# Four-layer graph network: adjacency and mask in halves, last block in halves, rows by one pass, new step order

## The chip, the cores and the metric

One Trainium2 chip, a program on 8 of its cores. Each core computes 2 of the 16 graphs and holds all weights; the cores don't talk to each other. The metric is the device time of the slowest core in microseconds.

## What is computed

Each graph has 512 nodes with 256 features and a symmetric 0/1 adjacency of 512 x 512 (int32). Four layers follow one another; each adds its result to x, from `h = relu(layernorm(x))`:

```python
# layer 0: one head, sum attention
hidden = h @ w;  e = leaky_relu(hidden @ a1 + (hidden @ a2).T, 0.1)
x = x + elu(softmax(where(adj, e, -1e9)) @ hidden)
# layer 1: 8 heads of 32, dot-product attention
x = x + relu(softmax(where(adj, q @ k.T / sqrt(32), -inf)) @ v) @ Wo
# layer 2: 8 heads of 32, sum attention
e = leaky_relu(s_i + s_j, 0.2);  x = x + elu(softmax(where(adj, e, -inf)) @ (h @ W))
# layer 3: 8 heads, dot-product attention with a gate
c = softmax(where(adj, q @ k.T / sqrt(32), -inf)) @ v
g = sigmoid(concat(c, h) @ Wg.T + bg);  x = x + g * h + (1 - g) * c
```

## The kernel before

**Steps.** The work is cut into 502 steps, written down in one string, `TABLE` (L65). A step is a kind, a block v and further numbers. The block v = 2 * layer + graph, so v = 0 and 1 are layer 0 of graphs 0 and 1, v = 2 and 3 layer 1, v = 4 and 5 layer 2, v = 6 and 7 layer 3. Each engine runs one fixed program: it takes the steps in the order of `TABLE` shifted by its own row of `DELAY` (L122, a number of places for each kind), through `engine_order` (L198). An engine does its part of a step, waits on semaphores for what it needs, and nothing overtakes within an engine. `MOVERS` (L109) says for each transposition whether ACT ("a") or DVE ("d") copies it out of PSUM, `EDGES` (L118) which engine makes the edge tile of a head in layer 2 (on ACT four ramps of 128x512, L675, and a minimum on DVE, L899; on DVE four operations, L905), `LEAKS` the same for layer 0's leaky relu.

**Kinds.** `stats` and `norm` are the layer norm (DVE, with a power on POOL); `ht` transposes the normalised rows (PE, copy by ACT). Layer 0: `w0` forms w @ (a1, a2) on PE and DVE copies it (L739); `s2` broadcasts one score vector, `v0` is the value product, `mask` turns the adjacency into 0 or -1e30 (DVE, L757), `e` makes a tile of 128x512 masked scores and its exponentials, `tr` transposes it, `pv0` multiplies by the values (L1104), `elu` and `elu2` finish. Layers 1 and 3: `qk` makes a product of 128x512 for four heads (L1059), split by ACT and DVE into a high and a low part (L627, L790); SP copies the parts with twelve DMAs into stacks of 96 rows (L491), so that `sc`, one matmul (L1089), gives a score tile; DVE adds the mask (L835), ACT takes the exponential (L699), `tr` (L1096) transposes, `pv` (L1123) multiplies by the values for a quarter of the block; `ri`, `rb`, `no` normalise by the row sums; `y` is layer 1's output product. Layer 2: `ad`, `wa` and `rows` (L1065, DVE L795 to L801) form s_i and s_j, `cols` turns them, `xp`, `xa`, `xb` split the weighted values into three bf16 parts, `maskt` transposes the mask, `bc` broadcasts a head's scores, `ms` are sums over all neighbours (L1174, copy by ACT L644), `pc` sums over a head's edges (L1193), and POOL combines both head by head (L588 to L595). `z2` divides. Layer 3's end: `cn` transposes c, `ga` and `gate` form the gate's product (L1165), ACT takes a tanh (L721), DVE two operations for each half (L949, L952), and SP stores a half of 256 KB (L501). In the last block `ga` is the part of the product that needs no second half of c.

**Buffers.** PSUM has 8 banks: three for scores (`pscore`, ring `SCORE_BANKS`), two for transpositions, one for the output (`pout`), two for the rest (`pmisc`, ring `MISC`, in the order of the steps). The adjacency of both graphs lies in the buffers of the transposed probabilities, `probs_t`.

**Loads.** SP issues x of graph 0 in two halves, the two small layer-0 weights, x of graph 1, the adjacency of graph 0 and of graph 1 (1 MB each, one DMA each, L450), then all other weights. Ahead of the first transposition, between `w0` and `ht`, PE runs small filler transpositions (L968).

## Time and profile before

| | |
|---|---|
| median of 3 runs | 318.73 us (318.59 to 319.55) |
| the profiled execution | 319.26 us |
| its span, slowest core | 317.5 us (others 316.6 to 317.4) |
| PE / PE weight load | 295.1 us (93%) / 226.7 us (71%) |
| DVE / ACT / POOL | 250.6 us (79%) / 226.3 us (71%) / 61.0 us (19%) |
| granted TensorE clock | 0.995 to 1.000 on all cores |
| DMA | 20.68 MB, 26.2% of 16 engines' span |

PE's busy time has modelled ends, since matmuls are pipelined, so it is read as occupied time and not as work at peak. The busy shares are means over stages with different limits, so the view by stages comes first. In a row of the timeline the first number is the start in us from the span's start, the second the duration, and the bracket at the end, where there is one, the idle time of the engine before it and what ended it. "<-issue" means that nothing the profile shows was waited for. A row may stand for several instructions in a run (x and a count).

### The profile page before, as it was taken

Reading aid. Unit: us, or ns where it says so; the run is one execution under the profiler, and the core shown is the slowest. Engines: PE = TensorE matmul, PEld = TensorE weight load, DVE = VectorE, ACT = ScalarE, POOL = GpSimd, SP = SyncE. Lnnn points to the kernel's source line nnn. Section 1 sums busy time; section 2 is a strip of 40 time slices with the busy share of each in tenths; the row PEclk is TensorE's granted clock in tenths of the full one; section 3 lists DMA queues with packets and bytes.
Section 4 is the critical chain, followed back from the end, with each engine's and each line's share of the span. In section 5 each row is a group of like instructions: output and inputs, shape, how many; then the busy total and the mean of one; then the engine's idle time right before and its main releaser. Section 6 shows DMA issues by size and latency. Waiting matters only on the chain.

```text
span 317.5 us, 7548 instructions; the slowest of 8 cores (316.6 to 317.5 us)
## 1 busy us (share of the span) xinstructions
PE 295.1 (93%) x2700; PEld 226.7 (71%) x2700; DVE 250.6 (79%) x626; ACT 226.3 (71%) x535; POOL 61.0 (19%) x112
## 2 busy tenths in 40 slices
PE   7999787999999999899979898999996999999993
PEld 7778556577777587799755677589865657878772
DVE  2699846999987977999994589888989658965735
ACT  1378343999997689946886298974898779897721
POOL 2200100320000115447610013516841000000000
PEclk9999999999999999999999999999999999999999
DMA  6990007163440271000000800053000261700001
GB/s 149 276 316 23 0 3 160 40 133 67 100 100 4 62 146 59 2 2 6 3 0 2 185 13 1 2 116 87 4 0 3 52 148 32 169 33 3 33 2 66
DMA packets 14890, 20.68 MB, mean 65 GB/s; under 512 B 2307, under 2 KB 7686, under 8 KB 14854
## 3 DMA queue, kind: packets, MB, share of 16 engines
q1 hardware_dynamic: 14854, 20.20, 26.2%
q8 instruction: 22, 0.36, 0.5%
q14 instruction: 14, 0.11, 0.1%
HBM read 6.56 MB, written 1.05 MB: 24 GB/s over the span
## 4 chain that ended last, share of the span: by engine, by line
PE 63%; ACT 7%; DVE 3%; POOL 3%; issue 2%; SPq 1%; DMA 1%; POOLq 0%; ACTq 0%; DVEq 0%
PE ptrans L1096 14%; PE pscore L1089 8%; PE pmisc L1059 8%; PE pout L1123 8%; PE ptrans L1193 5%; PE pmisc L1051 4%; PE pmisc L1174 4%; ACT probs L699 3%; PE pmisc L1165 2%; PE pmisc L1137 2%; PE pscore L1165 2%; PE pscore L1182 2%; ACT probs_t L708 2%; SPq L491 1%; PE pmisc L1020 1%
## 5 line engine op out<-in xcount | busy, mean ns | idle before, releaser
L699 ACT ACTIVATE probs<-probs,shift 128x512 f32<-128x512 f32 x128 | 91.5, 718 | 9.8 <-DVE shift L835 9.6
L835 DVE CUSTOM_DVE_ANT_0 probs<-pscore,mask 128x512 f32<-128x512 f32 x128 | 84.0, 686 | 16.0 <-issue 11.4
L1096 PE MATMUL ptrans<-ident,probs 128*128 128x128 f32 x544 | 78.4, 275 | 7.2 <-ACT probs_t L708 4.7
L1096 PEld LDWEIGHTS ptrans<-ident,probs 128*128 128x128 f32 x544 | 63.1, 140 | 26.9 <-issue 10.4
L708 ACT ACTIVATE probs_t<-ptrans 128x512 f32<-128x512 f32 x94 | 54.3, 594 | 11.0 <-PE ptrans L1096 10.0
L1089 PE MATMUL pscore<-stack 96*128 96x512 f32 x128 | 52.8, 465 | 1.3 <-DMA stack<-split 0.7
L533 POOL TENSOR_TENSOR rstd<-vare,power 128x4 f32<-128x4 f32 x8 | 8.1, 1014 | 126.6 <-DVE vare L780 126.6
L1123 PE MATMUL pout<-probs_t,val 128*32 128x256 f32 x512 | 30.7, 382 | 0.0
L905 DVE SCALAR_TENSOR_TENSOR edges<-pscore,steep_sj,edge_t 128x512 bf16<-128x512 f32 x40 | 27.0, 743 | 1.5 <-PE pscore L1182 1.0
L1089 PEld LDWEIGHTS pscore<-stack 96*128 96x128 f32 x128 | 22.2, 190 | 6.5 <-issue 2.8
L1193 PE MATMUL ptrans<-part,edges 128*128 128x66 bf16 x768 | 25.7, 193 | 0.4 <-ACT part L665 0.4
L426 DVE COPY probs_t<-ptrans 128x512 f32<-128x512 f32 x34 | 23.3, 686 | 3.5 <-PE ptrans L1096 3.2
L1193 PEld LDWEIGHTS ptrans<-part,edges 128*128 128x128 bf16 x768 | 24.6, 97 | 1.8 <-issue 1.0
L699 ACT ACTIVATION_READ_ACCUMULATOR probs<-probs,shift 128x1 f32 x128 | 25.0, 195 | 0.0
L1123 PEld LDWEIGHTS pout<-probs_t,val 128*32 128x32 f32 x512 | 15.1, 109 | 11.8 <-issue 2.4
L790 DVE TENSOR_TENSOR split<-pmisc,split 128x512 fp32r<-128x512 f32 x16 | 11.0, 690 | 10.7 <-ACT split L627 10.4
L1104 PE MATMUL pmisc<-val,vx 128*128 128x256 f32 x64 | 15.3, 384 | 4.4 <-DVE split L790 1.6
L1104 PEld LDWEIGHTS pmisc<-val,vx 128*128 128x128 f32 x64 | 11.6, 189 | 6.9 <-issue 2.5
L627 ACT ACTIVATE split<-pmisc 128x512 fp32r<-128x512 f32 x16 | 9.5, 594 | 8.9 <-PE pmisc L1059 8.9
L612 ACT ACTIVATE ht<-pmisc 128x512 f32<-128x512 f32 x16 | 9.1, 597 | 9.3 <-PE pmisc L1020 9.3
L772 DVE BATCH_NORM_STATS2 bn<-x 128x6 f32<-128x256 f32 x32 | 11.4, 414 | 5.3 <-DMA x<-in_x 5.3
L665 ACT ACTIVATE part<-ptrans 128x264 f32<-128x264 f32 x16 | 6.3, 394 | 12.6 <-PE ptrans L1193 12.6
(139 smaller groups left out, 484.3 us busy)
## 6 DMA issues: line engine op xcount, KB each, us to landing
stack<-split SPq DMA_DIRECT2D x96, 128.0 KB, 2.4
probs_t<-in_adj SPq DMA_DIRECT2D x2, 1024.0 KB, 12.9
x<-in_x SPq DMA_DIRECT2D x4, 256.0 KB, 5.2
result<-hn SPq DMA_DIRECT2D x4, 256.0 KB, 2.2
w_v<-in_wv SPq DMA_DIRECT2D x2, 256.0 KB, 8.6
w_qk<-in_wg SPq DMA_DIRECT2D x1, 512.0 KB, 4.6
ot<-in_w0t SPq DMA_DIRECT2D x1, 256.0 KB, 3.9
w_s<-in_w SPq DMA_DIRECT2D x1, 256.0 KB, 6.4
```

The source lines that it names most:

```text
L426: return copy(dst, bank[:, :].rearrange("p (c q) -> p c q", c=NT))
L699: sc.activation(buf[:, :], buf[:, :], ACT.Exp, scale=-1.0, bias=shift[g][:, step[2]:step[2] + 1], accum_out=sums[g][:, b, t, head:head + 1 ...
L708: move_probs_t(act, step, lambda o, i: sc.activation(o, i, ACT.Copy))\
L835: vec.tensor_tensor_reduce(out=probs[turn(step, SCORES) % RING][:, :], in0=pscore[turn(step, SCORE_BANKS) % 3][:, :], in1=mask[g][:, t, :] ...
L905: ins = vec.scalar_tensor_tensor(out=dst[:, t, :], in0=row[:, :], scalar=steep_sj[g][:, t, h:h + 1], in1=edge_t[g][:, t, :], op0=ALU.is_lt ...
L1051: last = mm(bank[:, D * k:D * k + D], hts[:, c, P * t:P * t + P], wv[:, c, :], start=c == 0, stop=c == DC - 1)
L1059: last = mm(bank[:, :], wp[:, c, P * b:P * b + P], hts[:, c, :], start=c == 0, stop=c == DC - 1)
L1089: mm(score_bank(step)[:, :], stack[b][:, 0, head, P * t:P * t + P], stack[b][:, 1, head, :], start=True, stop=True).then_inc(S["scores_mad ...
L1096: last = nc.tensor.transpose(dst[:, P * c:P * c + P], src[:, P * c:P * c + P], ident[:, :])
L1104: last = mm(bank[:, 0:D], src[:, c, :], val[g][:, c, 0:D], start=c == 0, stop=c == NT - 1)
L1123: last = mm(pout[32 * head:32 * head + 32, 2 * P * half:2 * P * (half + 1)], val[g][:, c, col:col + DK], src[:, head, c, :], start=c == 0, ...
L1193: last = mm(dst[:, 2 * XW * t:2 * XW * (t + 1)], src[:, c, P * t:P * t + P], part3[k][:, c, h, :], start=n == 0, stop=n == 3 * NT - 1)
```

## The change

**Adjacency and mask.** The adjacency of each graph is loaded by two DMAs of 512 KB, each with its semaphore, and the step mask is split into mask:g.0 and mask:g.1, one DVE operation of 128x1024 each. e:t needs only the half t // 2; `maskt` and the first use of `probs_t` wait for the second half.

**Rows.** The operand of `rows` is 104 columns wide instead of 40: columns 0 to 7 hold s_j, 32 to 39 minus s_i, and 64 to 71 and 96 to 103 s_j again, so that one maximum over 40 partitions and one subtraction over 40 replace four operations. `ad` has 16 small operations instead of 8, and the signs in `cols` are turned.

**Last block.** no:7.1 and cn:7.1 are replaced by nh:7.0, nh:7.1 (normalisation of half of the columns) and ch:7.0, ch:7.1 (two transpositions each). pv:7.3 writes to a score bank instead of `pout`. The last gate, gate:7.1, is done tile by tile: two tanh, two pairs of DVE operations, two stores of 128 KB.

**Order.** `TABLE`, `MOVERS`, `EDGES` and `DELAY` are new throughout; there are 506 steps. What comes out for the engines in the stretches that are spoken of below:

```
DVE, start
 before  stats:0 norm:0 w0 stats:1 norm:1 mask:0 e:0.0 e:0.1 mask:1 e:0.2 e:0.3 pv0:0.0 pv0:0.1 e:1.0 e:1.1 elu:0.0 pv0:0.2 pv0:0.3
         e:1.2 elu2:0.0 elu:0.1 tr:1.0 elu2:0.1 stats:2 pv0:1.0 tr:1.1 pv0:1.1 pv0:1.2 norm:2 tr:1.2 e:1.3 qk:2.0.0 elu:1.0 qk:2.0.1
 after   stats:0 w0 norm:0 stats:1 mask:0.0 norm:1 mask:0.1 e:0.0 e:0.1 mask:1.0 e:0.2 e:0.3 pv0:0.0 e:1.0 pv0:0.1 e:1.1 elu:0.0 tr:0.2
         mask:1.1 pv0:0.2 elu2:0.0 pv0:0.3 e:1.2 elu:0.1 tr:1.0 elu2:0.1 stats:2 pv0:1.0 pv0:1.1 pv0:1.2 tr:1.2 norm:2 e:1.3 qk:2.0.0
PE, end of layer 0
 before  v0:1.3 tr:1.0 tr:1.1 pv0:1.0 pv0:1.1 tr:1.2 pv0:1.2 ht:2.0 ht:2.1 qk:2.0.0 qk:2.0.1 tr:1.3 pv0:1.3 vp:2.0 vp:2.1 sc:2.0 sc:2.1
 after   v0:1.3 tr:1.0 tr:1.1 pv0:1.0 tr:1.2 pv0:1.1 pv0:1.2 ht:2.0 ht:2.1 qk:2.0.0 qk:2.0.1 tr:1.3 pv0:1.3 vp:2.0 wa sc:2.0 sc:2.1 vp:2.1
DVE, layer 2 to layer 3 of graph 0
 before  sc:3.28 z2:4 no:3.0 elu:4.0 elu:4.1 sc:3.29 elu2:4.0 elu2:4.1 stats:6 sc:3.30 sc:3.31 norm:6 tr:3.30 ri:3.1 qk:6.0.0
 after   sc:3.28 sc:3.29 z2:4 elu:4.0 elu:4.1 elu2:4.0 elu2:4.1 stats:6 no:3.0 sc:3.30 sc:3.31 norm:6 maskt:1.1 ri:3.1 tr:3.30 qk:6.0.0
ACT, ahead of the sums ms of graph 1
 before  tr:6.8 xa:5.0 xa:5.1 xa:5.2 xb:5.0 xa:5.3 xb:5.1 sc:6.13 xb:5.2 qk:6.1.0 tr:6.10 xb:5.3 qk:6.1.1 tr:6.11 sc:6.14 sc:6.15 tr:6.12
         ms:5.0 bc:5.2 ms:5.1 ms:5.2 pc:5.0 ms:5.3
 after   xa:5.0 xa:5.1 xa:5.2 xb:5.0 xa:5.3 xb:5.1 sc:6.13 xb:5.2 qk:6.1.0 qk:6.1.1 xb:5.3 bc:5.0 sc:6.14 sc:6.15
         ms:5.0 bc:5.2 ms:5.1 pc:5.0 ms:5.2 ms:5.3
PE, end
 before  pv:7.2 pv:7.3 ga:7.1 cn:7.1 gate:7.0 gate:7.1
 after   pv:7.2 pv:7.3 ch:7.0 gate:7.0 ga:7.1 ch:7.1 gate:7.1
```

The diff, cut to its core:

```diff
 MOVERS = {
-    0: "aaaa",
-    1: "dddd",
-    2: "aaaddaaadaaaadadddaaaddadaddaaaa",
-    3: "adaaadaaaadadaaddaadaaaaaaaaaada",
-    6: "aaaadaaaadaaaadaaaaaaaaaaadadaad",
-    7: "daaadadaaaaaaaaaadadaadaaadaadaa",
+    0: "aada",
+    1: "dadd",
+    2: "aaaadaaadaaaaddddaadadadaaadaaad",
+    3: "aaaaaadaaadaaaaaadaaaaaaaaaaaada",
+    6: "aaddaaaadddaaadaaaaaaaaaadddadda",
+    7: "daaaaadaaadddaddaaaddaaaaaddaaaa",
 }
 
-EDGES = {4: "daadddda", 5: "ddaddada"}
+EDGES = {4: "ddaaddad", 5: "adadddda"}
...
+SCORE_BANKS = sorted(users("sc", "bc", "ga") + [("pv", 7, 3)], key=PLACE.get)
...
-                sp.dma_start(adj[g].rearrange("p (t n) -> p t n", t=NT),
-                             adj_in[g, :, :].rearrange("(t p) n -> p t n", p=P)).then_inc(adj_loaded[g], 16)
+                for j in range(2):
+                    sp.dma_start(adj[g].rearrange("p (t n) -> p t n", t=NT)[:, 2 * j:2 * j + 2, :],
+                                 adj_in[g, 2 * P * j:2 * P * (j + 1), :].rearrange("(t p) n -> p t n", p=P))\
+                        .then_inc(adj_loaded[g][j], 16)
...
+                if step == LAST:
+                    for k in range(2):
+                        t = 2 * step[2] + k
+                        sp.wait_ge(S["tile_ready"], portion("tile_ready", step, k, 2))
+                        sp.dma_start(out[g, P * t:P * t + P, :], hn[g][:, t, :]).then_inc(out_stored, 16)
+                    return
...
+                    if step == LAST:
+
+                        act.wait_ge(S["gate_made"], done("gate_made", step))
+                        for k in range(2):
+                            sc.activation(tanh[g][step[2]][:, k, :], bank[:, D * k:D * k + D], ACT.Tanh, scale=0.5)\
+                                .then_inc(S["tile_tanh"], 1)
...
-                        for o, first in ((1, h), (0, 32 + h)):
-                            ins = vec.tensor_copy(flat[rows_h, first:first + 45:44], a_cols[rows_h, :, o])
+                        for first in (h, 64 + h, 96 + h):
+                            vec.tensor_copy(flat[rows_h, first:first + 109:108], a_cols[rows_h, :, 1])
+                        ins = vec.tensor_scalar(flat[rows_h, 32 + h:141 + h:108], a_cols[rows_h, :, 0], -1.0, None,
+                                                op0=ALU.mult)
...
-                    dve.wait_ge(adj_loaded[g], 16)
-                    vec.tensor_scalar(mask[g][:, :, :].rearrange("p t n -> p (t n)"), adj[g], 0.0, MASKED,
-                                      op0=ALU.is_equal, op1=ALU.mult).then_inc(S["mask_ready"], 1)
+                    j = step[2]
+                    dve.wait_ge(adj_loaded[g][j], 16)
+                    half = slice(2 * N * j, 2 * N * (j + 1))
+                    vec.tensor_scalar(mask[g][:, :, :].rearrange("p t n -> p (t n)")[:, half], adj[g][:, half], 0.0,
+                                      MASKED, op0=ALU.is_equal, op1=ALU.mult).then_inc(S["mask_ready"], 1)
...
-                    vec.tensor_reduce(top[0:8, 12:13], bank[0:8, :], axis=AX_X, op=ALU.max)
-                    vec.tensor_reduce(top[32:40, 12:13], bank[0:8, :], axis=AX_X, op=ALU.max).then_inc(link_dve, 1)
+                    vec.tensor_reduce(top[0:40, 12:13], bank[64:104, :], axis=AX_X, op=ALU.max).then_inc(link_dve, 1)
                     dve.wait_ge(link_dve, w.next_link())
-                    vec.tensor_scalar(rows[g][0:8, :], bank[0:8, :], top[0:8, 12:13], None,
-                                      op0=ALU.subtract).then_inc(link_dve, 1)
-                    dve.wait_ge(link_dve, w.next_link())
-                    vec.tensor_scalar(rows[g][32:40, :], bank[32:40, :], top[32:40, 12:13], None,
-                                      op0=ALU.add).then_inc(S["rows_ready"], 1)
+                    vec.tensor_scalar(rows[g][0:40, :], bank[0:40, :], top[0:40, 12:13], None,
+                                      op0=ALU.subtract).then_inc(S["rows_ready"], 1)
                 if kind == "e":
...
+                if kind == "nh":
+
+                    half = step[2]
+                    dve.wait_ge(S["out_made"], done("out_made", ("pv", v, 2 + half)))
+                    dve.wait_ge(S["rb_ready"], done("rb_ready", ("rb", v, 1)))
+                    dve.wait_ge(S["gate_made"], done("gate_made", before(step, "gate")))
+                    src = pscore[turn(("pv", v, 3), SCORE_BANKS) % 3] if half == 1 else pout
+                    cols_h = slice(2 * P * half, 2 * P * (half + 1))
+                    vec.tensor_tensor(ot[:, 1, cols_h], src[:, cols_h], rb[:, cols_h], ALU.mult)\
+                        .then_inc(S["oth_ready"], 1)
...
+                if kind == "ch":
+
+                    dve.wait_ge(S["ch_made"], done("ch_made", step))
+                    half = slice(2 * step[2], 2 * step[2] + 2)
+                    c = bank[:, :].rearrange("p (t d) -> p t d", t=NT)[:, half, :]
+                    vec.scalar_tensor_tensor(out=hn[g][:, half, P:D], in0=hn[g][:, half, P:D], scalar=0.0, in1=c,
+                                             op0=ALU.max, op1=ALU.subtract)
+                    vec.tensor_tensor(x[g][:, half, P:D], c, x[g][:, half, P:D], ALU.add).then_inc(S["ch_used"], 1)
...
+                    for k in range(2 if step == LAST else 1):
+
+                        if step == LAST:
+                            dve.wait_ge(S["tile_tanh"], portion("tile_tanh", step, k, 2))
+                            half, th, ready = slice(2 * j + k, 2 * j + k + 1), tanh[g][j][:, k:k + 1, :], "tile_ready"
+                        else:
+                            dve.wait_ge(S["tanh_ready"], done("tanh_ready", step))
+                            half, th, ready = slice(2 * j, 2 * j + 2), tanh[g][j], "y_ready"
+                        vec.scalar_tensor_tensor(out=hn[g][:, half, :], in0=th, scalar=1.0, in1=hn[g][:, half, :],
+                                                 op0=ALU.add, op1=ALU.mult).then_inc(link_dve, 1)
+                        dve.wait_ge(link_dve, w.next_link())
+                        vec.scalar_tensor_tensor(out=hn[g][:, half, :], in0=hn[g][:, half, :], scalar=0.5,
+                                                 in1=x[g][:, half, :], op0=ALU.mult, op1=ALU.add)\
+                            .then_inc(S[ready], 1)
...
+                    bank = score_bank(step) if (v, quarter) == (7, 3) else pout
```

## Rows read from the trace of the kernel before

**Rows 1.** Busy time by stage: from:to, length, PE, PEld, DVE, ACT, POOL, clock, DMA
```profile
34.00:55.00 21.00, 17.03 (x74) 12.53 (x75) 13.15 (x43) 6.86 (x14) 1.01 (x1) 1.00 0.25 56
55.00:128.00 73.00, 71.78 (x531) 52.15 (x530) 64.45 (x171) 65.19 (x163) 12.52 (x20) 1.00 0.35 79
128.00:169.00 41.00, 37.78 (x624) 32.22 (x624) 39.16 (x84) 30.50 (x71) 17.93 (x35) 1.00 0.01 3
...
232.00:246.00 14.00, 10.73 (x97) 8.07 (x96) 12.80 (x37) 12.36 (x27) 3.47 (x7) 1.00 0.01 2
246.00:300.00 54.00, 53.30 (x387) 39.42 (x386) 38.92 (x99) 44.97 (x110) 0.00 (x0) 1.00 0.30 69
```

**Rows 2.** Timeline of the first 18 us: start, duration, engine, line, operation
```profile
7.71 0.95 PE L1003 MATMUL pmisc<-a,ot 128*128 128x2 f32 x8
7.99 1.59 DVE L785 TENSOR_SCALAR hn<-x,mv,rstd 128x256 f32<-128x256 f32 x4 [1.25 <-POOL rstd L533]
...
11.22 0.75 DVE L772 BATCH_NORM_STATS2 bn<-x 128x6 f32<-128x256 f32 x2 [0.58 <-DMA x<-in_x]
...
15.59 1.23 DVE L757 TENSOR_SCALAR mask<-probs_t 128x2048 bf16<-128x2048 int32 x1 [0.27 <-DMA probs_t<-in_adj]
...
17.00 0.69 DVE L811 CUSTOM_DVE_ANT_0 probs<-ez,mask 128x512 f32<-128x512 f32 x1 [0.18 <-DVE mask L757]
```

**Rows 3.** View of the adjacency's loads (L450), then of the stores (L501)
```profile
DMA to landing us min/median/max: 11.2/12.9/14.5
...
DMA to landing us min/median/max: 2.1/2.2/2.3
```

**Rows 4.** Groups by line and shape: count, busy us, mean ns, idle before
```profile
L708 ACT ACTIVATE probs_t<-ptrans 128x512 f32<-128x512 f32 x94 | 54.3, 594 | 11.0 <-PE ptrans L1096 10.0
...
L675 ACT ACTIVATE edges<-pscore,steep_sj 128x512 bf16<-128x512 f32 x24 | 14.5, 695 | 0.4
...
L785 DVE TENSOR_SCALAR hn<-x,mv,rstd 128x256 f32<-128x256 f32 x32 | 11.2, 415 | 2.9 <-POOL rstd L533 2.9
```

**Rows 5.** Timeline from the end of layer 0 to the first score
```profile
36.41 0.67 DVE L415 COPY vx<-ptrans 128x512 f32<-128x512 f32 x1
...
37.19 1.97 PE L1104 MATMUL pmisc<-val,vx 128*128 128x256 f32 x8 [1.33 <-issue]
...
42.22 0.60 PE L1020 MATMUL pmisc<-ident,hn 128*128 128x128 f32 x4
...
48.08 7.67 SPq L491 DMA_DIRECT2D stack<-split  x12
...
54.40 1.03 PE L1089 MATMUL pscore<-stack 96*128 96x512 f32 x3
```

**Rows 6.** Timeline of DVE at the rows of graph 0, layer 2
```profile
111.46 0.68 DVE L795 TENSOR_REDUCE small<-pmisc 8x1 f32<-8x512 f32 x1 [0.70 <-PE pmisc L1065]
...
112.87 0.74 DVE L798 TENSOR_SCALAR ez<-pmisc,small 8x512 f32<-8x512 f32 x1
```

**Rows 7.** Timeline of DVE between layers 2 and 3 of graph 0
```profile
158.73 0.68 DVE L863 SCALAR_TENSOR_TENSOR ot<-pout,rb 128x512 f32<-128x512 f32 x1
...
163.06 1.40 DVE L772 BATCH_NORM_STATS2 bn<-x 128x6 f32<-128x256 f32 x4
```

**Rows 8.** Timeline of ACT's last ms copies, both graphs, and of POOL's first head
```profile
138.22 0.39 ACT L644 ACTIVATE vx<-pmisc 128x264 f32<-128x264 f32 x1 [1.02 <-PE pmisc L1174]
...
215.73 0.39 ACT L644 ACTIVATE vx<-pmisc 128x264 f32<-128x264 f32 x1 [1.02 <-PE pmisc L1174]
...
216.26 0.45 POOL L588 TENSOR_TENSOR diff<-vx,part 128x132 f32<-128x132 f32 x1 [8.38 <-issue]
```

**Rows 9.** Timeline of the end
```profile
312.37 0.60 ACT L721 ACTIVATE ez<-pscore 128x512 f32<-128x512 f32 x1 [0.27 <-PE pscore L1165]
...
313.48 0.69 DVE L949 SCALAR_TENSOR_TENSOR hn<-ez,hn 128x512 f32<-128x512 f32 x1
314.19 0.69 DVE L952 SCALAR_TENSOR_TENSOR hn<-hn,x 128x512 f32<-128x512 f32 x1
```

131 lines of the change are left out of this document (71 added, 60 removed), and 32 rows, old and new, of the table DELAY.

## The prediction

> **What bounds the kernel now.** I read the view by stages first [rows 1]. From 55 to 128 us PE is busy 71.8 of 73 us, and from 246 to 300 us 53.3 of 54: there the end moves only if TensorE gets less work. A count of PE's steps in both orders, each at its length in the trace, gives the same sum (a transposition 0.44 us, a quarter of pv 1.86, and so on, 275 us with and without the change), so nothing is won in the dense stretches. What can be won is PE's idle time: 4.0 us of the 21 between 34 and 55 us, 3.2 of 41 between 128 and 169, 3.3 of 14 between 232 and 246, and the 5 us behind PE's last matmul. Then I read the instructions in order of time in those stretches, for what ended each wait, and the costs by line and shape.
>
> The profiled execution took 319.26 us (span 317.5 and 1.8 around it); the median of the three runs is 318.73, so 0.5 us goes off at the end. After 55 us no input or weight load is waited for, so a gain won ahead of 55 us moves all that follows by the same amount, unless the new order loses it again.
>
> **The head, part one: mask in halves.** Today DVE's mask of graph 0 starts at 15.59 us, as its 1 MB lands (issue to landing 11.2 us for the first adjacency, 14.5 for the second), and the first step e starts at 17.00 [rows 2]. Loads land one after the other: x of graph 1 at 11.2, the adjacencies at 15.5 and 19.3, about 4 us per MB [rows 2, 3], so the halves should land near 13.4, 15.5, 17.4 and 19.3. DVE's new order is stats:0, w0, norm:0, stats:1, mask:0.0, norm:1, mask:0.1, e:0.0, e:0.1, mask:1.0, e:0.2. The small copy w0 now stands ahead of norm:0 and waits for PE's w0 matmuls, which end near 8.66 [rows 2]; norm:0 starts at 8.9 and not 8.0, and the broadcast of s2, which also stands behind one v0 more, is ready 1.6 us later, near 15.2. That is covered by the wait for the adjacency: mask:0.1 runs at 15.5 to 16.2, and e:0.0 starts at 16.3, 0.7 us earlier. mask:1.0 then takes 0.6 us ahead of e:0.2 instead of 1.2, so e:0.2 starts 1.1 to 1.2 us earlier. Without the cover (the half landing at 13.4 or earlier would not help, as e stands behind the second half) the w0 wait would cost its 0.9 us.
>
> All of this is used up before stats:2. DVE is full there, and its new order puts a transposition copy (tr:0.2, 0.68 us) and mask:1.1 (0.6 us) ahead of stats:2: 1.3 us added against 1.2 won. I put stats:2 where it is, bounds -1.2 and +0.5.
>
> The Trainium skill, VectorE: DVE Perf Modes, section on the fixed extra latency per instruction of operations with a source in SBUF, says that a large tile pays this once and small tiles each time, and advises at least 512 elements. That speaks against the halves of 256 columns in the last block. The trace has a normalisation of 256 columns at 415 ns [rows 4], and by the rule (an estimate from its formula) an f32 half would be 0.42 us against 0.69 whole, a pair costing 0.16 more. I reach 0.42 from the row alone, so the sum is the same.
>
> **The head, part two: the order round layer 1's start.** Here is the largest term. Today tr:1.1 is copied by DVE behind stats:2, at 36.41 us, and pv0:1.1 starts at 37.19 after PE idled 1.33 us; pv0:1.2 idles 0.83 more, and ht:2.0 starts at 42.22 although its input was normalised at 39.0 [rows 5]. In the new order ACT copies tr:1.1 (movers "dadd"), at about 33.5, PE puts tr:1.2 ahead of pv0:1.1, and DVE copies tr:1.2 ahead of norm:2. By the same lengths: pv0:1.0 34.2 to 36.0, tr:1.2 to 36.5, pv0:1.1 to 38.2, pv0:1.2 to 40.0, ht:2.0 at 40.1. So ht, the q and k products, and SP's twelve copies into the stacks start 2.1 us earlier (today at 48.08) [rows 5]. The first score is at 54.40, right behind the v product; in the new order it stands ahead of vp:2.1, with wa's 0.8 us moved there from 64 us into idle time of PE. SP's twelve issues of 0.64 us set the pace of the score heads, so the gain past this point is that of the first issue: **-2.1**, with bounds of -0.7 (only the e gain) and -3.0 (wa's time comes on top). The sixteen small operations of ad instead of eight (148 to 164 ns each, pitch 0.12) add 1.0 us on DVE ahead of elu2:1.0, while PE computes pv0:1.3 and vp:2.0; if that cover went, it would cost the 1.0.
>
> **Third layer's rows.** Four DVE operations, 0.68, 0.68, 0.74 and 0.74 us [rows 6], become two, 0.68 and 0.74: 1.4 us less on DVE, twice. Their widths on partitions grow (8 to 40), with the same 512 columns. On PE the wider stationary operand (104 columns for 40) moves the same 512 columns. For graph 0 (111 us) PE is dense and other steps lie ready: 0. For graph 1 PE idles 0.8 us near 189. I take **-0.2** in all, bounds 0 and -1.4.
>
> **Transition from layer 2 to 3, graph 0.** Today DVE does z2, then no:3.0 (158.73 us, 0.6), elu, elu, sc:3.29, elu2, and stats:6 at 163.06 [rows 7]. New: sc:3.29 ahead of z2 and no:3.0 behind stats:6. Two operations of 0.6 us leave the path z2 to stats to norm to ht:6, which PE waits for (its 3.2 idle us between 128 and 169 [rows 1]): **-1.0**, bounds 0 and -1.9. The mask transposition maskt:1.1 (0.7 us on DVE) is moved in behind norm:6, into 2.6 us in which DVE waited for split: nothing, or 0.7 if that cover goes. Ahead of it four copies of graph 1's layer 1 (tr:3.12, 3.15, 3.16, 3.19) go from DVE to ACT, whose copies cost 0.59 us each [rows 4], and ACT is full from 121 to 130 us. Three stand ahead of the sums ms:4, whose last copy starts POOL's chain of heads. ACT idles 2 us among the ms copies, so not all of it counts: **+0.5**, bounds 0 and +1.6.
>
> **Transition of graph 1 (200 to 246 us).** For v=6 eleven copies lie on DVE instead of six, which takes 2 to 3 us from ACT, where PE waited for ACT copies. The order z2:5 to norm:7 is unchanged. POOL's chain of heads starts at 216.26 us, right behind ACT's last ms copy at 215.73 [rows 8], and runs without a gap of over 0.4 us to 234.95. On ACT one edge ramp (four of 0.70 us [rows 4], bc:5.0) now stands ahead of ms:5.0, and four copies, 2.2 us, are gone from there: about even. I take **-0.5**, bounds -1.6 and +2.4. Waits on the other queues: POOL keeps its step order, and SP keeps its order, with two more loads at the start (0.5 us of issue each, behind which only weights stand that are used after 43 us).
>
> **The last block.** Today the last matmul ends at 312.3, tanh at 312.97, then DVE is still at gate:7.0 and does the last pair at 313.48 and 314.19, ending 314.88; the store lands 2.2 us after issue [rows 3, 9]. New: half of no, the transposition and gate:7.0 run while PE computes ga:7.1. PE's total behind pv:7.3 is the same 5.3 us (ga 3.2, transpositions 0.45, gates 1.75). Then two tanh of 0.4, and four DVE halves of 0.42: 312.8 to 314.4. The last store leaves 0.5 us earlier with 128 KB: **-0.5**, bounds 0 and -1.0. The first of the two stores lies beside the second half's work.
>
> The Trainium skill, DMA: Bandwidth & Descriptors, section on the anatomy of one DMA, puts about 2.0 us of each transfer down as fixed. This trace agrees with 2.1 to 2.3 us for 256 KB; so half the bytes bring little. By the page's fit (an estimate) it would be 0.3 us.
>
> **Sum:** -2.1 -0.2 -1.0 +0.5 -0.5 -0.5 = **-3.8 us**. 319.26 - 3.8 = 315.5 for the profiled execution, 318.73 - 3.8 = **314.9 us** for the median.
>
> **The rivals.** *The order holds more than I walked.* 506 steps are sorted anew on four engines, and my walk covers four stretches; if the terms come at their far ends (-3.0, -1.4, -1.9, -1.0), the sum is -7.3: 311.4 us. For it: 27 us in which PE isn't computing by that count; against: the dense stretches. Chance 0.15.
> *Only the local edits tell.* The stack copies and heads take up the 2.1 us, and the transitions give back what they win, as each fixed order waits somewhere else: -0.2 -0.5 = 318.0 us, no change. For it: what DVE won with e was used up before stats:2. Chance 0.15.
> *ACT becomes last where the sums ms start POOL's heads.* It has one ramp more ahead of ms:5.0 (2.4 us) and three copies more ahead of ms:4.0 (1.6 us). It decides if ACT's last ms copies come later, relative to ht:4 and ht:5, than today's 138.2 and 215.7, as POOL is gapless behind them up to z2 [rows 8]. With the head's and the tail's gains but without the transitions' this is 318.73 - 2.1 - 0.5 + 4.0 = 320.1 us. For it: ACT 9.8 of 10 us busy from 120 to 130; against: ACT idle half of 210 to 220. Chance 0.15.
> My forecast has 0.55.
>
> **Numbers.** A measurement of this kernel tells 0.3% (1 us) from no change. The forecast case alone spans 312.5 to 317.3. From the cases: faster by over 0.3% 0.70, within it 0.15, slower 0.15. The range must leave out no more than 0.2: it goes from 311.5 to 319.3, with the far end of the gains, the unchanged case and the lower part of the slower one.
>
> **What would show it.** In the changed profile: e:0.0 near 16.3 us and not 17.0; ht:2.0 near 40.1, SP's first stack copy near 46.0 and the first score between 51 and 52.5; two DVE operations in place of four at the rows; stats:6 3 to 3.5 us earlier than 163.06; the last ms copies on ACT 1.5 to 3 us ahead of 138.2 and 215.7; from PE's last matmul to the end 4.7 us instead of 5.2. The prediction is wrong if POOL's heads start no earlier than today (the ACT rival), if PE's idle time has grown in 55 to 128, or if the head's gain is found at 55 us and gone at 128.

## The result, and the profile after

| | before | after |
|---|---|---|
| median time | 319.10 us (318.59 to 319.55, 4 runs) | 314.02 us (313.50 to 315.07, 4 runs) |
| span of the slowest core | 317.5 us | 312.1 us (others 311.0 to 311.9) |
| PE / DVE / ACT busy | 295.1 / 250.6 / 226.3 us | 294.4 / 249.2 / 224.2 us |

The ratio is 0.9842, 95% interval 0.9828 to 0.9856: 5.0 us faster, against 3.8 forecast. PE's busy time is 0.7 us less, so what went is in the main PE's waiting. View by stages of the changed kernel, core 5, the stages cut where the same work now lies (columns as in [rows 1]):

```profile
34.00:53.00 19.00, 16.60 (x80) 12.57 (x79) 13.75 (x52) 8.31 (x18) 1.01 (x1) 1.00 0.21 46
53.00:125.50 72.50, 71.56 (x531) 53.37 (x530) 61.93 (x167) 65.88 (x165) 12.36 (x20) 1.00 0.38 84
125.50:164.50 39.00, 36.86 (x622) 31.34 (x621) 36.50 (x80) 31.23 (x72) 17.95 (x35) 1.00 0.01 3
227.00:241.00 14.00, 11.17 (x114) 8.20 (x111) 13.07 (x39) 12.23 (x29) 4.24 (x9) 1.00 0.01 2
241.00:295.00 54.00, 53.69 (x393) 40.15 (x392) 43.41 (x110) 42.73 (x105) 0.00 (x0) 1.00 0.30 69
```

PE's idle time, length less busy, is 2.4 us in the first stage (4.0 in [rows 1]), 0.9 in the second (1.2), 2.1 in the third (3.2), 2.8 in the fourth (3.3) and 0.3 in the last (0.7).

**The head.** Timeline of the first 20 us, DVE alone (start, duration, engine, line, operation; the bracket is the idle time before it):

```profile
9.13 0.17 DVE L762 COPY w_s<-pmisc 128x4 f32<-128x4 f32 x1 [2.14 <-PE pmisc L1054]
9.21 1.37 DVE L812 TENSOR_SCALAR hn<-x,mv,rstd 128x256 f32<-128x256 f32 x4
12.53 0.69 DVE L784 TENSOR_SCALAR mask<-probs_t 128x1024 bf16<-128x1024 int32 x1
...
15.43 0.69 DVE L784 TENSOR_SCALAR mask<-probs_t 128x1024 bf16<-128x1024 int32 x1
16.03 0.68 DVE L834 CUSTOM_DVE_ANT_0 probs<-ez,mask 128x512 f32<-128x512 f32 x1
...
19.15 0.69 DVE L784 TENSOR_SCALAR mask<-probs_t 128x1024 bf16<-128x1024 int32 x1
```

e:0.0 starts at 16.03 and not 17.00 [rows 2]; a half mask takes 0.69 us, so a pair costs 0.15 us more than the whole one of 1.23. Norm:0 is 1.2 us later: it stands behind w0, for which DVE waited 2.14 us. Next the timeline from the end of layer 0 to the first score, to be laid beside [rows 5]:

```profile
33.38 0.43 DVE L957 TENSOR_SCALAR ez<-hn 128x512 f32<-128x512 f32 x1 [1.08 <-ACT hn L721]
...
35.11 1.97 PE L1155 MATMUL pmisc<-val,vx 128*128 128x256 f32 x8 [0.59 <-issue]
35.53 1.40 DVE L799 BATCH_NORM_STATS2 bn<-x 128x6 f32<-128x256 f32 x4
36.92 0.60 PE L1147 MATMUL ptrans<-ident,probs 128*128 128x128 f32 x4
37.35 3.62 PE L1155 MATMUL pmisc<-val,vx 128*128 128x256 f32 x16
...
40.81 0.60 PE L1071 MATMUL pmisc<-ident,hn 128*128 128x128 f32 x4
...
46.67 8.58 SPq L501 DMA_DIRECT2D stack<-split  x12
...
47.92 1.97 PE L1155 MATMUL pmisc<-val,vx 128*128 128x256 f32 x8 [1.62 <-DVE split L817]
...
52.26 0.70 PE L1140 MATMUL pscore<-stack 96*128 96x512 f32 x2
```

The waits of 1.33 and 0.83 us ahead of pv0:1.1 and pv0:1.2 are gone: both run as one row of 3.62 us behind tr:1.2. Ht:2.0 (L1071) starts 1.4 us earlier than in [rows 5], the stack copies 1.4, the first score 2.1. SP's twelve issues take 8.6 us here and took 7.7 before, so the last of them ends only 0.5 us earlier.

**The rows of layer 2, graph 0.** Timeline, DVE and PE, to be laid beside [rows 6]:

```profile
109.62 0.69 DVE L822 TENSOR_REDUCE small<-pmisc 40x1 f32<-40x512 f32 x1 [0.65 <-PE pmisc L1116]
110.35 0.74 DVE L824 TENSOR_SCALAR ez<-pmisc,small 40x512 f32<-40x512 f32 x1
...
111.70 0.44 PE L1122 MATMUL pmisc<-ident,ez 40*128 40x40 f32 x4
```

**The transitions and the end.** Timeline rows of the last copy of ms on ACT and POOL's first head (graph 0, then graph 1), and stats:6 between them, to be laid beside [rows 7, 8]; then the end, beside [rows 9]:

```profile
135.06 0.86 ACT L660 ACTIVATE vx<-pmisc 128x264 f32<-128x264 f32 x2
136.07 0.76 POOL L604 TENSOR_TENSOR diff<-vx,part 128x132 f32<-128x132 f32 x1 [8.46 <-ACT vx L660]
...
159.14 1.40 DVE L799 BATCH_NORM_STATS2 bn<-x 128x6 f32<-128x256 f32 x4
...
211.73 0.39 ACT L660 ACTIVATE vx<-pmisc 128x264 f32<-128x264 f32 x1 [1.02 <-PE pmisc L1235]
212.25 0.44 POOL L604 TENSOR_TENSOR diff<-vx,part 128x132 f32<-128x132 f32 x1 [8.79 <-issue]
...
306.68 1.03 PE L1226 MATMUL pscore<-w_qk,ot 128*128 128x256 f32 x4
...
307.74 0.66 ACT L740 ACTIVATE ez<-pscore 128x256 f32<-128x256 f32 x2 [3.59 <-PE pscore L1226]
308.26 0.43 DVE L1000 SCALAR_TENSOR_TENSOR hn<-ez,hn 128x256 f32<-128x256 f32 x1 [0.62 <-ACT ez L740]
...
309.51 0.42 DVE L1003 SCALAR_TENSOR_TENSOR hn<-hn,x 128x256 f32<-128x256 f32 x1
```

Stats:6 is 3.9 us earlier than 163.06. The last ms copies start at 135.5 (the second of the pair) and 211.7, against 138.2 and 215.7. The last matmul ends at 307.71; from there to the end are 4.4 us, against 5.2. The last store's 128 KB take 1.8 us from issue to landing (2.2 for 256 KB):

```profile
result<-hn SPq DMA_DIRECT2D x3, 256.0 KB, 2.2
...
result<-hn SPq DMA_DIRECT2D x2, 128.0 KB, 1.8
```

### The profile page after: what moved, and what is told of

The parts are those of the page before. It is cut to its first block, busy times and chain, and to the rows that moved or that the text cites. A ratio compares the mean times of both kernels' runs of the same rounds, so it can differ in the third digit from the quotient of the medians.

```text
span 312.1 us, 7564 instructions; the slowest of 8 cores (311.0 to 312.1 us)
## 1 busy us (share of the span) xinstructions
PE 294.4 (94%) x2700; PEld 227.9 (73%) x2700; DVE 249.2 (80%) x640; ACT 224.2 (72%) x533; POOL 60.3 (19%) x112
## 4 chain that ended last, share of the span: by engine, by line
PE 75%; DVE 7%; ACT 5%; issue 5%; POOL 5%; SPq 2%; DMA 1%; DVEq 0%; POOLq 0%; ACTq 0%
PE ptrans L1147 14%; PE pmisc L1110 8%; PE pscore L1140 7%; PE pout L1175 6%; PE pmisc L1155 5%; PE ptrans L1254 4%; PE pmisc L1102 4%; PE pmisc L1235 4%; PE pout L1019 3%; PE pmisc L1071 3%; PE pscore L1226 2%; PE pmisc L1226 2%; PE pmisc L1084 2%; PE pmisc L1189 2%; PE pscore L1243 2%
## 5 line engine op out<-in xcount | busy, mean ns | idle before, releaser
L724 ACT ACTIVATE probs_t<-ptrans 128x512 f32<-128x512 f32 x91 | 52.1, 592 | 9.2 <-PE ptrans L1147 8.4
L1140 PE MATMUL pscore<-stack 96*128 96x512 f32 x128 | 52.5, 463 | 1.0 <-DVE shift L858 0.7
L434 DVE COPY probs_t<-ptrans 128x512 f32<-128x512 f32 x37 | 25.0, 686 | 9.1 <-PE ptrans L1147 9.1
L1175 PE MATMUL pout<-probs_t,val 128*32 128x256 f32 x480 | 29.0, 382 | 0.2 <-DVE ot L886 0.2
L1175 PEld LDWEIGHTS pout<-probs_t,val 128*32 128x32 f32 x480 | 14.4, 109 | 11.2 <-issue 3.4
L691 ACT ACTIVATE edges<-pscore,steep_sj 128x512 bf16<-128x512 f32 x24 | 14.6, 700 | 1.0 <-PE pscore L1243 0.6
L1110 PE MATMUL pmisc<-ht,w_qk 128*128 128x512 f32 x32 | 15.0, 594 | 0.0
```

Source lines behind the costliest of these rows:

```text
L434: return copy(dst, bank[:, :].rearrange("p (c q) -> p c q", c=NT))
L691: ins = sc.activation(dst[:, t, :], pscore[turn(step, SCORE_BANKS) % 3][:, :], ACT.Relu, scale=-1.0, bias=steep_sj[g][:, t, h:h + 1])
L724: move_probs_t(act, step, lambda o, i: sc.activation(o, i, ACT.Copy))\
L1110: last = mm(bank[:, :], wp[:, c, P * b:P * b + P], hts[:, c, :], start=c == 0, stop=c == DC - 1)
L1140: mm(score_bank(step)[:, :], stack[b][:, 0, head, P * t:P * t + P], stack[b][:, 1, head, :], start=True, stop=True).then_inc(S["scores_mad ...
L1175: last = mm(bank[32 * head:32 * head + 32, 2 * P * half:2 * P * (half + 1)], val[g][:, c, col:col + DK], src[:, head, c, :], start=c == 0, ...
```

## The experiments

**How they are read.** For each kernel I found PE's steps in the trace of each core and took the start of a step as the median over the 8 cores. The table has that start less the one of the kernel before, in us (the first row: the start itself). A gain made in a stretch is the difference of two columns.

```
               tr:0.0  ht:2.0  ht:4.0  ms:4.3  ht:6.0  ms:5.3  ht:7.0  cn:6.1     end
before          20.79   42.07  107.74  136.47  167.51  213.76  244.50  272.39  317.16
after           -1.56   -1.61   -1.96   -2.92   -3.47   -3.98   -4.49   -4.87   -5.54
edits_alone     -0.19   -0.22   -0.21   -0.46   -0.45   -0.69   -0.67   -1.22   -1.89
order_alone     -1.43   -0.52   -1.13   -1.00   -1.54   -1.38   -1.87   -2.43   -2.39
head_new        -1.21   -1.26   -1.33   -1.59   -1.58   -1.79   -1.78   -1.95   -2.68
undo_rows       -1.30   -1.27   -1.88   -1.75   -2.31   -2.13   -2.64   -3.37   -4.01
rows_latecols   -1.70   -1.69   -2.32   -2.42   -2.98   -2.80   -3.32   -4.06   -4.72
undo_mask       -1.57   -0.66   -1.15   -2.11   -2.66   -3.08   -3.58   -4.32   -4.99
mover1          -1.40   -0.32   -0.60   -1.57   -2.12   -2.69   -3.20   -3.81   -4.49
norm_back       -1.23   -1.29   -1.63   -2.59   +1.80   +1.29   +0.78   +0.05   -0.63
norm_only       -1.59   -1.64   -1.97   -2.93   -3.33   -3.68   -4.18   -4.78   -5.52
norm_back_act   -1.33   -1.39   -1.75   -2.72   -2.91   -3.12   -3.64   -4.21   -4.91
act_back        -1.92   -1.98   -2.32   -2.02   -2.03   -1.50   -1.94   -2.61   -3.31
w0_cols         -1.92   -1.94   -2.27   -3.22   -3.77   -4.27   -4.78   -5.47   -6.21
```

Five of these kernels (after, the three norm kernels, act_back) have the same program up to ht:4.0 and yet differ there by 0.7 us, all of it present at tr:0.0: the arrival of the inputs varies from execution to execution (on core 3 of act_back, the latest of all, the last part of x landed at 12.7 us, against 10.4 in its median core). So I read differences within a row, from ht:4.0 on, and medians of times only beside them.

How far such a difference can be trusted shows in the cores of one kernel. From ht:2.0 to ht:4.0 the eight cores of before take 65.65 to 65.69 us and those of the changed kernel 65.30 to 65.34; from ht:4.0 to ms:4.3 they take 28.73 to 28.74 and 27.77 to 27.79; from ms:5.3 to ht:7.0, 30.74 to 30.78 and 30.21 to 30.26. There 0.1 us is a difference. From ht:6.0 to ms:5.3 single cores are up to 0.3 us off the median. From ht:7.0 to cn:6.1 it is otherwise: some cores take 27.1 us and others 27.5 to 28.1. In the changed kernel the longer ones are five of eight, in before six, in undo_mask none. Where I looked, a longer core waited for a stack copy (core 2 of the changed kernel 0.7 us, core 0 of before 0.9) and a shorter one didn't. Waits of core 2 of the changed kernel from 240 to 268 us:

```profile
PEld pscore L1140 <- DMA stack<-split: 0.7, 1, 0.7
```

So the 0.4 us that the table has in this stretch for the changed kernel, and the 0.6 to 0.7 for most of the others, aren't gains of a program: the shortest cores take 27.06 us in before and 27.14 in the changed kernel.

### 1. The edits alone, the order alone

edits_alone has all local edits in the order of before, order_alone the new order with none of the edits:

```diff
# edits_alone: TABLE, MOVERS, EDGES and DELAY of before
- lk:0.0 mask:0 ... mask:1 ...
+ lk:0.0 mask:0.0 mask:0.1 ... mask:1.0 mask:1.1 ...
- pv:7.3 tr:7.31 no:7.1 ga:7.1 cn:7.1 gate:7.0 gate:7.1
+ tr:7.31 nh:7.0 pv:7.3 ch:7.0 gate:7.0 nh:7.1 ga:7.1 ch:7.1 gate:7.1
# order_alone: the new plan; one mask step a graph, 40 columns and four operations for the rows,
# no:7.1 and cn:7.1 and whole stores in the last block
```

> The four edits (adjacency and mask in halves, rows by one pass, last block in halves) in the order, movers, edge makers and delays of the kernel before. Theory A (nearly all comes from the order): mask 0 to -0.3, rows -0.2, last block -0.5 to -0.6, so 318.3 us, 0.8 below the kernel before (319.1). Theory B (the shorter rows pass stands on the path from layer 2's rows to POOL's heads, once for each graph, up to 1.4 us each): 316.5 us or less. Place to look: ht:4 to the last ms copy 1 us shorter only under B.

Measured: 318.28 us, ratio 0.9953 (0.9931 to 0.9975). The time is the 318.3 expected for edits that bring little in the old order; by the ratio the gain is 1.5 us and not 0.8. From ht:4.0 to ms:4.3 it is 0.25 us, far from theory B.

> The new order, movers, edge makers and delays, but with one DMA and one mask operation for each graph (at the places of mask:0.1 and mask:1.0), four DVE operations at the rows, and the whole last block as before. Theory A: 319.1 - 5.1 + 0.8 = 314.8 us. Theory B: what the edits carry is missing here: 316.5 us or more.

Measured: 317.54 us, ratio 0.9927 (0.9897 to 0.9956), and not 314.8. Edits -1.5 us, order -2.3, both -5.0 by the ratios: 1.2 us exist only where both are there. The intervals of the first two are 0.7 and 0.9 us wide to either side, so the times alone don't show this; the table does, with 1.9, 2.4 and 5.5 at the end. The table says where: at ht:2.0 the order alone has gained 0.5 us and the changed kernel 1.6; between ht:4.0 and ms:4.3 the order alone loses 0.1 and the changed kernel gains 1.0. It also says what needs no partner. The last block's gain comes with the edit in either order: from cn:6.1 to the end edits_alone gains 0.67 us and order_alone nothing. The gains from ms:4.3 to ht:6.0 (0.55) and from ms:5.3 to ht:7.0 (0.5) are the order's: order_alone has both whole and edits_alone neither.

### 2. The new head, the rest of the order as before

```diff
+ ORDER: steps of the new TABLE up to vp:2.1, then the old one
+ DELAY and MOVERS of the new plan for these steps only; all local edits stay
```

> The four edits, the new order up to the second v product of layer 1, graph 0 (about the first 53 us), and the old order from there. Theory A: the head's gain (1.4 us at ht:2.0, 2.1 at the first score in the changed kernel's profile) moves all behind it: 318.3 - 1.8 = 316.5 us. Rival C: the old order behind it was made for the old arrival times and takes the gain up: 318 us, with the gain there at the first score and gone by ht:4.

Measured: 316.76 us, ratio 0.9906 (0.9876 to 0.9936), as expected if the head's gain lasts. It does. The kernel to compare with is edits_alone, which has the same edits: against it head_new has 1.1 us at ht:4.0 and 1.1 at ht:7.0, while PE is dense for most of the 137 us between.

### 3. Which part of the head

```diff
# undo_mask
- mask:0.0 ... mask:0.1, mask:1.0 ... mask:1.1     # two loads, two operations a graph
+ mask:0 (where mask:0.1 stood), mask:1 (where mask:1.0 stood)
# mover1
-    1: "dadd",
+    1: "dddd",
```

> The changed kernel with the adjacency of a graph again as one load and its mask as one DVE operation (1.23 us), at the places of the second half of graph 0 and the first half of graph 1 in the new order. Theory A, halves and order need each other: order_alone, which has no halves, starts ht:2.0 only 0.5 us earlier than the kernel before, the changed kernel 1.6 us earlier; so here ht:2.0 starts 1.1 us later than in the changed kernel and the time is 314.0 + 1.1 = 315.1 us. Rival B, order_alone lost the 1.1 us through its rows or its last block and not through the mask: DVE stands full ahead of stats:2 anyway and ht:2.0 moves by under 0.3 us, 314.0 to 314.3 us.

Measured: 314.97 us, ratio 0.9857 (0.9838 to 0.9875). Ht:2.0 is 1.0 us later than in the changed kernel, ht:4.0 0.8: theory A. Tr:0.0 starts at the same time in both; from there to ht:2.0 the cores take 22.0 to 22.3 us here and 21.2 to 21.4 in the changed kernel. The timeline of DVE shows the whole mask and e:0.0, which stands 0.7 us later than in the changed kernel:

```profile
15.31 1.22 DVE L780 TENSOR_SCALAR mask<-probs_t 128x2048 bf16<-128x2048 int32 x1
16.71 0.69 DVE L830 CUSTOM_DVE_ANT_0 probs<-ez,mask 128x512 f32<-128x512 f32 x1 [0.18 <-DVE mask L780]
```

In the old order the halves gained no more than 0.2 us at ht:4.0 (edits_alone), which the arrival of the inputs can make alone, and nothing between tr:0.0 and ht:2.0 (21.24 us in both). There mask:1.1 stood right behind mask:1.0, ahead of e:0.2; only the new order puts it nine places on in DVE's queue, so that graph 1's mask costs e:0.2 0.69 us instead of 1.4. That this is the reason is read from the orders; no run puts mask:1.1 back there alone.

> The changed kernel with one thing put back: the transposition copy tr:1.1 goes by DVE again (behind stats:2) and not by ACT. Theory A, the prediction's head step (PE waited 1.33 and 0.83 us for this copy): pv0:1.1 and ht:2.0 start 1.3 to 2.0 us later, the gain is found at every later step, and the time is 315.3 to 316.0 us. Rival B, it is PE's new order (tr:1.2 ahead of pv0:1.1) that fills the wait, and who copies matters little: ht:2.0 later by 0.4 us or less, time 314.0 to 314.4 us.

Measured: 316.46 us, ratio 0.9902 (0.9878 to 0.9927). With the common start taken off, ht:2.0 is 1.1 us later and ht:4.0 1.2, somewhat less than theory A's 1.3 to 2.0 and far from B's 0.4. The wait is back, ahead of pv0:1.1 in PE's timeline, though tr:1.2 is still ahead of it:

```profile
38.46 3.69 PE L1155 MATMUL pmisc<-val,vx 128*128 128x256 f32 x16 [0.89 <-issue]
```

The time of this profiled execution, 316.0 us, is above what the table gives, since core 0 got its inputs 1.4 us later than the median core and the slowest core is the time.

### 4. The rows

```diff
# undo_rows (L822 to L824 of the changed kernel)
- one maximum over 40 partitions, one subtraction over 40
+ four operations over 8 partitions each; 40 columns; ad of eight operations
# rows_latecols: undo_rows, and
+ PE takes cols:4 behind sc:3.14 and cols:5 behind sc:6.10; ACT takes them one place later
```

> The changed kernel with four DVE operations at the rows and the narrow operand, all else as changed. Theory A: 0.2 slower than the changed kernel, 314.2 us. Theory B: 1 to 2.8 us slower, 315 to 316.8 us.

Measured: 315.63 us, ratio 0.9871 (0.9836 to 0.9906); ht:4.0 to ms:4.3 loses 0.13 us where the changed kernel gains 0.96, so 1.1 us hang on graph 0's rows. From ht:6.0 to ms:5.3, where graph 1's rows lie, it takes 46.43 us and the changed kernel 45.70: 0.7 more, of which 0.3 is PE's wait at cols:5 and 0.4 one for ACT's copy behind it. Against these 1.8 us stands a cost of the edit: from ht:2.0 to ht:4.0 the changed kernel takes 65.30 us and undo_rows 65.06. PE stands there 0.52 and not 0.27 us for a transposition copy of DVE, at 63.4 us; that the eight further operations of ad, which lie ahead in DVE's queue, are the reason is likely and not shown. So the edit is worth 1.5 us. Timeline of PE in undo_rows at cols:4:

```profile
112.60 0.41 PE L1124 MATMUL pmisc<-ident,ez 40*128 40x40 f32 x4 [0.72 <-DVE ez L826]
```

PE stands 0.72 us for DVE's last row operation; in the changed kernel it didn't wait. The forecast of no cost at graph 0 ("PE is dense and other steps lie ready") read the density of the old order. In that order tr:3.7, sc:3.12, vp:4.0, tr:3.8, sc:3.13 and sc:3.14 lay between rows:4 and cols:4 on PE; the new one leaves vp:4.0, sc:3.12 and sc:3.13, and what lies ready behind cols can't overtake.

> undo_rows (four DVE operations for the third layer's rows, 315.63 us) in which PE takes cols:4 and cols:5 later, behind the next scores (sc:3.14 and sc:6.10), as in the order before, and ACT reads them one place later. Theory A, what undoing the rows costs in the new order is PE standing in order at cols until DVE has done the rows: with other scores put ahead of cols the wait is filled, about 0.8 us come back, and the time is 314.7 to 315.0 us. Rival B, it is the 1.4 us of DVE itself, twice, that push all that follows on DVE: moving cols brings nothing, 315.5 us or more.

Measured: 314.82 us, ratio 0.9869 (0.9846 to 0.9892). The time lies in A's range, but the trace doesn't bear out A's size: from ht:4.0 to the end this kernel gains 2.40 us, undo_rows 2.13, so moving cols brought 0.27, and the rest of the 0.8 is the earlier start (by the ratios, 0.9869 and 0.9871, the two are the same). View by stages of PE, DVE and others from 110 to 116 us, core 5: changed kernel, undo_rows, rows_latecols, each from its own view:

```profile
110.00:116.00 6.00, 6.00 (x35) 4.97 (x34) 3.79 (x11) 4.70 (x17) 0.98 (x2) 1.00 0.72 159
```

```profile
110.00:116.00 6.00, 5.28 (x29) 4.25 (x28) 4.29 (x10) 3.62 (x15) 0.12 (x1) 1.00 0.79 169
```

```profile
110.00:116.00 6.00, 5.51 (x32) 4.51 (x31) 4.48 (x12) 4.07 (x16) 1.10 (x2) 1.00 0.81 192
```

PE idles 0, 0.72 and 0.49 us there. The wait at cols shrank by 0.23 us, the one score that was put ahead, and at graph 1 nothing came back. So the in-order wait at cols is one mechanism, shown with its place; the other part, DVE 1.4 us later with its next scores, fits what B says. The two weren't taken apart further.

### 5. The transition from layer 2 to layer 3

```diff
# all three: rb:3.0 behind sc:3.28 on PE and ACT, no:3.0 behind z2:4 on DVE
# norm_back and norm_back_act also
+ shift("dve", sc:3.29, behind elu:4.1)
# norm_back_act also
+ shift("act", sc:3.29, behind tr:3.25)
```

> The changed kernel with DVE's order between layers 2 and 3 of graph 0 as before: no:3.0 right behind z2:4 and sc:3.29 behind the two elu steps, so two operations of 0.6 and 0.7 us lie again ahead of stats:6 (rb:3.0 is issued earlier on PE and ACT so that no:3.0 can run). Theory A, the prediction's step: stats:6 and ht:6.0 start 0.6 to 1.3 us later, time 314.6 to 315.3 us. Rival B, PE is held there by other things (transposition copies on ACT): ht:6.0 within 0.3 us, time 313.9 to 314.3 us.

Measured: 318.53 us, ratio 0.9977 (0.9964 to 0.9989), beyond both theories: from ms:4.3 to ht:6.0 it loses 4.4 us. Timeline of its core 0:

```profile
158.83 0.68 DVE L870 CUSTOM_DVE_ANT_0 probs<-pscore,mask 128x512 f32<-128x512 f32 x1
159.56 0.72 ACT L727 ACTIVATE probs<-probs,shift 128x512 f32<-128x512 f32 x1 [2.82 <-DVE shift L870]
...
161.52 1.08 PE L1159 MATMUL ptrans<-ident,probs 128*128 128x128 f32 x4 [4.01 <-ACT probs_t L736]
```

And its view by stages there (the figure behind POOL's count is the granted clock as a share of 2.4 GHz):

```profile
160.00:162.00 2.00, 0.48 (x3) 0.51 (x4) 0.76 (x2) 2.00 (x6) 0.00 (x0) 0.72 0.00 0
162.00:164.00 2.00, 2.00 (x13) 1.84 (x12) 1.93 (x5) 0.98 (x2) 0.00 (x0) 0.50 0.00 0
```

I had moved sc:3.29 on DVE and left it first on ACT, ahead of elu:4.0 and the transposition copies. ACT waited 2.82 us for DVE, PE 4.01 for ACT's copy, and then PE ran at the lower level, 1.2 GHz, until 167.7 us: four transposition matmuls took 1.08 us there against 0.60 to 0.66 elsewhere.

> The changed kernel with no:3.0 alone (0.69 us) put back ahead of elu:4.0 on DVE, sc:3.29 left where the new order has it. norm_back, with both moved, took 318.5 us and not the 314.6 to 315.3 I expected: its trace shows ACT, whose order still had sc:3.29 first, waiting 2.82 us for DVE's shift, PE standing 4.01 us for ACT's copy, and PE's clock at 0.50 from 162 to 166 us. Theory A, that loss is ACT's in-order wait behind the one delayed score and the clock drop that came of it: with no:3.0 alone stats:6 is 0.6 us later, ht:6.0 0.3 to 0.8 us later than in the changed kernel, 314.3 to 314.9 us. Rival B, any operation ahead of stats:6 lets PE run dry and the clock fall: 316.5 us or more.

Measured: 314.89 us, ratio 0.9859 (0.9831 to 0.9887). The time is A's, but the cores say something else. From ms:4.3 to ht:6.0 six of them take 30.34 to 30.38 us, 0.1 less than in the changed kernel (30.47 to 30.52), and lose 0.2 by ms:5.3: no:3.0 ahead of stats:6, together with rb:3.0 that had to move with it, costs next to nothing at ht:6.0, and not A's 0.3 to 0.8. The other two, cores 1 and 5, take 32.00 and 31.53, and in them the clock fell. PE's row ahead of it in core 5, then the view by stages of the stretch in core 5 and in core 0, one of the six (core 1 is as core 5):

```profile
157.69 0.63 PE L1158 MATMUL ptrans<-ident,probs 128*128 128x128 f32 x4 [1.17 <-ACT probs_t L735]
```

```profile
158.36:161.76 3.40, 3.40 (x19) 2.80 (x17) 3.20 (x12) 1.32 (x4) 0.40 (x1) 0.50 0.00 0
```

```profile
158.30:161.70 3.40, 3.06 (x30) 2.47 (x32) 3.20 (x13) 2.24 (x5) 0.00 (x0) 1.00 0.00 0
```

So B, which expected 316.5 us or more from this, is out as a time and came true as a mechanism in two cores of eight, and core 1 is the slowest of this execution.

> norm_back with ACT's order put back as well: its sc:3.29 stands behind elu:4.1 and the copies tr:3.24 and tr:3.25 again, as in the kernel before. Theory A (in-order wait on ACT): the 2.82 us of waiting go, the clock holds, and what is left is the price of the two DVE operations ahead of stats:6, 0.6 to 1.3 us at ht:6.0: 314.6 to 315.3 us. Rival B (any operation ahead of stats:6 is enough): it stays at 317.5 to 318.5 us.

Measured: 314.65 us, ratio 0.9848 (0.9824 to 0.9872). The 2.82 us of waiting on ACT and the drop of the clock are gone, so they came from ACT's order, as A says. What the two DVE operations cost is 0.35 us at ht:6.0, taken from ht:4.0 on (-1.16 against -1.51), less than A's 0.6 to 1.3. All eight cores agree (30.84 to 30.87 us from ms:4.3 to ht:6.0), and norm_only differs from this kernel only in the place of sc:3.29: its six undisturbed cores take 30.34 to 30.38 us. So the loss comes with the score, and not with norm.

### 6. ACT or DVE

```diff
-    3: "aaaaaadaaadaaaaaadaaaaaaaaaaaada",
+    3: "aaaaaadaaadadaadddadaaaaaaaaaada",
- EDGES = {4: "ddaaddad", 5: "adadddda"}
+ EDGES = {4: "ddaaddad", 5: "ddadddda"}
```

> The changed kernel with ACT relieved as before: tr:3.12, 3.15, 3.16 and 3.19 (graph 0) copied by DVE again, and the edge ramp bc:5.0 (graph 1) on DVE again. The prediction put the copies ahead of the sums ms:4 on ACT at +0.5 us, bounds 0 and +1.6. Theory A, they cost what was predicted: with them back on DVE the sums ms:4.3 and POOL's heads come 0.3 to 0.6 us earlier than in the changed kernel, and about that is left of it at the end, 313.4 to 313.8 us. Rival B, DVE is the tighter engine in both places: ms:4.3 is 0.3 to 1.0 us later, 314.4 to 315.3 us. Graph 1 by itself (ms:5.0 relative to ms:4.3) moves by under 0.4 us under A.

Measured: 317.35 us, ratio 0.9927 (0.9898 to 0.9956); core 3 got its inputs 2.7 us later than the median core, so the table is the better measure. From ht:4.0 to ms:4.3 it loses 0.30 us where the changed kernel gains 0.96: the copies on DVE cost 1.3 us, the opposite of theory A and beyond B's 1.0. From ms:4.3 to ht:6.0 it gains nothing where the changed kernel gains 0.55, with a wait of PE of 0.78 us for a copy of DVE at 149.9 us. In graph 1 the ramp on DVE costs another 1.0 between ht:6.0 and ms:5.3 (+0.53 against -0.51). Timeline of PE, core 5: the copy in act_back and the same row in the changed kernel, then graph 1 in act_back:

```profile
124.22 0.63 PE L1147 MATMUL ptrans<-ident,probs 128*128 128x128 f32 x4 [1.36 <-DVE probs_t L434]
...
124.05 0.63 PE L1147 MATMUL ptrans<-ident,probs 128*128 128x128 f32 x4 [0.41 <-ACT probs_t L724]
...
208.83 1.64 PE L1254 MATMUL ptrans<-part,edges 128*128 128x66 bf16 x48 [0.90 <-DVE edges L938]
```

PE waits for DVE's copy and DVE's edge tile. In the changed kernel ACT is busy 6.00 of 6 us from 124 to 130 and DVE 5.13, and ACT is still the better place. This kernel isn't the old division of the work, though: tr:3.17 and bc:5.5, which ACT made before, stay on DVE, so DVE has one copy and one edge tile more than in the kernel before. What is shown is the price of handing these back in the new order.

### 7. A try to beat the changed kernel

```diff
+ shift("dve", w0:0, behind norm:0)
+ cols:4 and cols:5 one score later on PE, as in rows_latecols
```

> A try to beat the changed kernel: w0 stands behind norm:0 on DVE again (in the changed kernel DVE waited 2.14 us for it and norm:0 started at 9.21 us), and cols:4 and cols:5 stand one score later on PE (PE waited 0.36 us there), ACT reading them one place later. Theory A: norm:0, stats:1 and norm:1 start 0.7 to 1.2 us earlier but e:0.0 at most 0.4 us, as it waits for the adjacency's second half, and DVE is full ahead of stats:2, so ht:2.0 moves by 0.0 to 0.4 us; cols later wins up to 0.3 us; 313.4 to 314.0 us. Rival B: the later cols delay ACT's chain of xa, xb and ms, ms:4.3 up to 0.8 us later, 314.4 to 314.9 us.

Measured: 313.56 us, ratio 0.9813 (0.9789 to 0.9837), an interval that overlaps the changed kernel's. Timeline of DVE at norm:0 and e:0.0:

```profile
8.13 1.70 DVE L825 TENSOR_SCALAR hn<-x,mv,rstd 128x256 f32<-128x256 f32 x4 [1.25 <-POOL rstd L562]
...
15.51 0.68 DVE L847 CUSTOM_DVE_ANT_0 probs<-ez,mask 128x512 f32<-128x512 f32 x1
```

Norm:0 is 1.1 us earlier, e:0.0 0.5; but act_back, with w0 where the changed kernel has it, has the same gain at tr:0.0 and ht:2.0, so that much is the arrival of the inputs. From ht:4.0 to ms:4.3 it gains 0.95 us, as the changed kernel does: later cols neither win nor lose. What it has more, 0.3 us, lies between ht:7.0 and cn:6.1, where the two programs are the same and the changed kernel waited for stack copies. It isn't shown to be faster than the changed kernel.

## Why the prediction was nearly right, term by term

The forecast was 314.9 us, the time is 314.02, and the sum was 1.2 us short. That it came out within 1 us is in part luck, as the terms' misses go both ways (1.5 us too little gained in one, 0.45 too much in another). By the table's row of the changed kernel (core medians, 5.5 us in all):

| stretch | forecast | measured |
|---|---|---|
| head, to ht:4.0 | -2.1 | -2.0 |
| ht:4.0 to ms:4.3: rows 0, ACT copies +0.5 | +0.5 | -1.0 |
| ms:4.3 to ht:6.0 | -1.0 | -0.55 |
| ht:6.0 to ms:5.3: rows of graph 1 | -0.2 | -0.55 |
| ms:5.3 to ht:7.0: transition of graph 1 | -0.5 | -0.5 |
| ht:7.0 to cn:6.1: waits for stack copies | 0 | -0.4 |
| last block | -0.5 | -0.7 |

**The head** held in size, and its two mechanisms are there: mover1 and undo_mask each take about 1 us of it away. The closeness of 2.0 to 2.1 is luck. Five executions of the same program have 1.6 to 2.3 at ht:4.0; ht:2.0 gained 1.4 to 1.6 and not 2.1; and 0.36 us came between ht:2.0 and ht:4.0 (65.66 to 65.30), which the walk didn't have. There the prediction let SP's issues set the pace, yet the last issue is only 0.5 us earlier. Two more of its steps missed. I kept stats:2 where it is, bounds -1.2 and +0.5; it went from 34.30 to 35.53 us, as DVE now waits 1.08 us for ACT's hn, a wait that wasn't there before. And I put pv0:1.0 at 34.2 and ht:2.0 at 40.1; they came at 35.1 and 40.8. The first score is still inside its range (52.26, of 51 to 52.5), because with ACT as mover PE no longer stands behind stats:2, which is why stats:2 being late costs little. I also called the w0 wait covered by the adjacency. In the trace mask:0.1 follows norm:1 at once at 15.43, with no wait for a load: its half had landed at 13.95 (the whole in the kernel before at 15.57, where I had put the half too), norm:1 set e:0.0, and the cover had been used up.

**The rows** are the term that was mis-sized: -0.2 with bounds 0 and -1.4, measured 0.5 in the old order (edits_alone, -0.21 at ht:4.0 to -0.69 at ms:5.3) and 1.5 in the new one (1.1 and 0.7 at the two graphs, less 0.3 ahead of ht:4.0). The -1.5 is just outside the bounds. The cost was read from the old order's density, where the new order takes away the work between rows and cols.

**ACT's copies** had the wrong sign. I took +0.5 with bounds 0 and +1.6, so without a gain; act_back shows 1.3 us gained by them up to ms:4.3. (The sentence on them leaves out tr:3.17, which goes the other way, from ACT to DVE.) Reading that ACT was full (9.8 of 10 us) I didn't ask how long DVE's own queue was at the same place. This also settles the ACT rival: its point of decision, the last ms copies later than today, was far off (2.7 and 4.0 us earlier). The 4.0 is more than the 1.5 to 3 us I named.

**The transition of graph 0** brought half of the forecast: stats:6 is earlier, but ht:6.0 gained 0.55 and norm_back_act puts the two operations at 0.35. The step that failed is the path: the prediction let PE wait there for norm and ht:6. In both kernels ht:6.0 follows a transposition on PE at once. PE, before and then changed:

```profile
167.16 0.66 PE L1096 MATMUL ptrans<-ident,probs 128*128 128x128 f32 x4 [0.47 <-ACT probs L699]
167.66 1.04 PE L1020 MATMUL pmisc<-ident,hn 128*128 128x128 f32 x8
```

```profile
163.91 0.66 PE L1147 MATMUL ptrans<-ident,probs 128*128 128x128 f32 x4
164.40 0.60 PE L1071 MATMUL pmisc<-ident,hn 128*128 128x128 f32 x4
```

What PE waits for there is ACT's transposition copies (0.53 and 1.08 us at 156.3 and 158.0 in the changed kernel). So 3.9 us on stats:6 could bring little, and norm_only, with one of the two operations back ahead of it, loses nothing at ht:6.0 in six cores.

**The transition of graph 1** has the forecast size, 0.5 us from ms:5.3 to ht:7.0, and order_alone has it too; which of its handed-over copies brings it wasn't tested.

**The last block**: 0.8 us less behind the last matmul on the slowest core, 0.7 in the table, 0.5 forecast, from halves of 0.42 us and the last store's 1.8. The trace disagrees a little with "half the bytes bring little": 0.4 us of the 2.2. The fit of the Trainium skill (DMA: Bandwidth & Descriptors, the anatomy of one DMA), which the section makes for DMAs issued through GpSimd where these stores are SP's, gave an estimate of 0.3, closer than my reading of it. By the rule of the Trainium skill on the fixed extra latency (VectorE: DVE Perf Modes) a pair of f32 halves costs 0.16 us more than the whole (an estimate from its formula); the trace agrees, with two of 0.42 against 0.69.

**The rivals.** "Only the local edits tell" fell with order_alone and head_new. "The order holds more" was the right direction (-1.2 more), though not by the order as such: by order and edits together.

## What to carry to other kernels

Price an edit in the order that it will run in, not in the old one: the same two edits (mask halves, rows) were worth 0.7 us at most in the old order (0.2 at most and 0.5) and 2.3 in the new (0.8 and 1.5). Before an operation is taken off a path, look whether the engine that is to gain waits for that path at all: stats:6 came 3.9 us earlier and PE's next step from it 0.35 at most. When a copy is handed from one engine to another, look at what stands behind it on both queues; the engine with the higher busy share was the right place here. And where a step runs on several engines in fixed order, move it on all of them or on none: the same two operations cost 4.9 us at ht:6.0 with the score moved on DVE alone, and 0.35 with it moved on ACT too.

## What was not expected of the hardware

PE's clock: in norm_back one wait of 4.0 us of PE was followed by 6.8 us at 1.2 GHz in seven cores and 3.4 us in one. Waits of 0.5 to 1.6 us, as the changed kernel has at 47.9 and at 158.0, left it at 1.00 in all its cores. But in norm_only, with waits of 0.56 to 0.60 and 1.16 to 1.17 us, hardly longer than the changed kernel's 0.53 and 1.08, two cores of eight ran at 1.2 GHz for 3.4 us and lost 1.2 and 1.7 us by ht:6.0, while six had the same waits and kept 2.4 GHz. As the slowest core is the time, this alone can make an order slower.

The arrival of the inputs: programs that are the same up to ht:4.0 differ there by 0.7 us in the median core, and a single core can be 2.7 us late (core 3 of act_back), which then is the kernel's time. Half a microsecond of order can't be told from times here, only from steps within a trace.
